# Linear attention: the 1 of elu+1 is added by TensorE in the bank, and VectorE forms elu+1 in one instruction instead of two

### Which function is being tuned?

```python
B, T, D = (1, 256, 128)                      # here x is (2, 1024, 128)
H, DH, DV, DF = (16, 64, 64, 512)
...
def _phi(x):
    return jax.nn.elu(x) + 1.0

def _linear_attention(x, Wq, Wk, Wv, Wo):
    b, t, d = x.shape
    Q = _phi((x @ Wq).reshape(b, t, H, DH)).transpose(0, 2, 1, 3)
    K = _phi((x @ Wk).reshape(b, t, H, DH)).transpose(0, 2, 1, 3)
    V = (x @ Wv).reshape(b, t, H, DV).transpose(0, 2, 1, 3)
    KV = jnp.einsum('bhti,bhtj->bhtij', K, V)
    S = jnp.cumsum(KV, axis=2)
    z = jnp.cumsum(K, axis=2)
    num = jnp.einsum('bhti,bhtij->bhtj', Q, S)
    den = jnp.maximum(jnp.einsum('bhti,bhti->bht', Q, z), EPS_DEN)[..., None]
    out = (num / den).transpose(0, 2, 1, 3).reshape(b, t, H * DV)
    return out @ Wo
```

### Which lines change?

TensorE opens the bank of each key job and each pair job with a matmul of a row of ones by a row of ones (one row deep, 128 x 512 out, bfloat16), which sets the bank to 1, and the projections are added to it. ScalarE takes the exponential with a bias of -1. VectorE writes min(max(x + 1, 1), exp(x)) in one instruction; its separate minimum is gone. GpSimd fills the row of ones and the column of -1 at the start of the stage, and TensorE and ScalarE wait for them once.

```diff
--- before.py
+++ after.py
@@ -2032,6 +2032,8 @@
         z = sb("z", [P, OWN, ZW])
         sim = sb("sim", [PROJ, 4, NE1])
         ones = sb("ones", [PROJ, PROJ])
+        one_row = sb("one_row", [1, BANK], BF16)
+        minus_one = sb("minus_one", [P, 1])
         up = sb("up", [RSUM, D])
         proj = sb("proj", [P, OWN, PROJ])
         proj_sq = sb("proj_sq", [P, OWN, PROJ])
@@ -2052,6 +2054,7 @@
         xnn_ready = sem("xnn_ready")
         xn_ready = sem("xn_ready")
         small_in = sem("small_in")
+        one_ready = sem("one_ready")
         pool_ready = sem("pool_ready")
         squares_ready = sem("squares_ready")
         proj_ready = sem("proj_ready")
@@ -2079,6 +2082,8 @@
         @block.gpsimd
         def _(pool):
 
+            nc.gpsimd.memset(one_row[:, :], 1.0).then_inc(one_ready, 1)
+            nc.gpsimd.memset(minus_one[:, :], -1.0).then_inc(one_ready, 1)
             nc.gpsimd.tensor_copy(v[:, 0:PRIOR, :, LD], G.row("place")[:, PER_BATCH:PER_BATCH + PRIOR].unsqueeze(
                 2).to_broadcast([P, PRIOR, LH])).then_inc(ones_ready, 1)
             nc.gpsimd.memset(v[:, PRIOR:NS, :, LD], 1.0).then_inc(ones_ready, 1)
@@ -2089,6 +2094,7 @@
 
         @block.scalar
         def _(act):
+            act.wait_ge(one_ready, 2)
             for job in order:
                 kind = job[0]
                 if job in exp_jobs:
@@ -2098,7 +2104,8 @@
                     act.wait_ge(done, count(order, job))
                     if n >= 4:
                         act.wait_ge(dve_kept, count(dve_jobs, exp_jobs[n - 4]))
-                    nc.scalar.activation(exps[:, n % 4, :], bank[bank_of(job)][:, :], ACT.Exp).then_inc(exp_ready, 1)
+                    nc.scalar.activation(exps[:, n % 4, :], bank[bank_of(job)][:, :], ACT.Exp, bias=minus_one[:, :]
+                                         ).then_inc(exp_ready, 1)
                 elif kind == "h1":
 
 
@@ -2174,7 +2181,6 @@
                     n = exp_jobs.index(job)
 
                     dve.wait_ge(exp_ready, n + 1)
-                    link(nc.vector.tensor_scalar(exps[:, n % 4, :], exps[:, n % 4, :], 1.0, None, ALU.min))
                     if kind == "k":
                         _kind, t, g = job
 
@@ -2184,7 +2190,7 @@
                     else:
                         m = job[1]
                         dst = qk[:, m // 4, 2 * (m % 4):2 * (m % 4) + 2, :].rearrange("p c t -> p (c t)")
-                    nc.vector.scalar_tensor_tensor(dst, src[:, :], 1.0, exps[:, n % 4, :], ALU.add, ALU.max
+                    nc.vector.scalar_tensor_tensor(dst, src[:, :], 1.0, exps[:, n % 4, :], ALU.max, ALU.min
                                                    ).then_inc(dve_kept, 1)
                 elif kind == "h1":
 
@@ -2287,6 +2293,11 @@
 
         @block.tensor
         def _(pe):
+            def add_one(out):
+
+                nc.tensor.matmul(out[:, :], one_row[:, 0:P], one_row[:, :], start=True, stop=False,
+                                 skip_group_check=True)
+
             def wait_bank(job):
 
                 before = emptied_before(job)
@@ -2295,6 +2306,7 @@
                 elif before is not None:
                     pe.wait_ge(dve_kept, count(dve_jobs, before))
 
+            pe.wait_ge(one_ready, 1)
             for job in order:
                 kind = job[0]
                 if kind != "st" and not (kind == "s" and job[1] % 2):
@@ -2316,20 +2328,23 @@
                     if t == QUAD:
                         pe.wait_ge(dve_kept, count(dve_jobs, ("h1",)))
                     at = MATS1[f"l_{kind}"][0] + g * BANK
+                    if kind == "k":
+                        add_one(out)
                     for m, (i, j) in enumerate(PAIR_TERMS):
                         last = nc.tensor.matmul(out[:, :], G.h1T_pair[:, i, t * P:(t + 1) * P],
-                                                G.qkv_pair[:, j, at:at + BANK], start=(m == 0),
-                                                stop=(m == len(PAIR_TERMS) - 1))
+                                                G.qkv_pair[:, j, at:at + BANK], start=(m == 0 and kind == "v"),
+                                                stop=(m == len(PAIR_TERMS) - 1), skip_group_check=True)
                 elif kind == "qk":
                     m = job[1]
 
                     pe.wait_ge(dve_kept, count(dve_jobs, ("h1",)))
+                    add_one(out)
                     for i in range(2):
                         f = MATS1["l_q" if m < 4 else "l_k"][0] + (2 * (m % 4) + i) * P
                         for k, (x, y) in enumerate(PAIR_TERMS):
                             last = nc.tensor.matmul(out[:, i * OWN_T:(i + 1) * OWN_T], G.qkv_pair[:, x, f:f + P],
-                                                    G.h1T_pair[:, y, own_cols], start=(k == 0),
-                                                    stop=(k == len(PAIR_TERMS) - 1))
+                                                    G.h1T_pair[:, y, own_cols], start=False,
+                                                    stop=(k == len(PAIR_TERMS) - 1), skip_group_check=True)
                 elif kind == "s":
                     a, g, second = job[1] // 4, job[1] // 2 % 2, job[1] % 2
                     if second:
```

### What does the profiler show before the change?

One profiled execution on the slowest core, in us unless ns is written; L12 is line 12 of the kernel. 1 busy time (PEld: TensorE's weight loads), 2 busy tenths in 40 slices (PEclk: granted clock), 3 DMA queues, 4 the chain that ended last, 5 costly groups with the idle time before them and its releaser, 6 DMA issues. The chain is left out here.

```text
span 623.4 us, 14702 instructions; the slowest of 8 cores (618.3 to 623.4 us)
## 1 busy us (share of the span) xinstructions
PE 583.9 (94%) x5522; PEld 361.9 (58%) x5522; DVE 493.4 (79%) x1508; ACT 435.9 (70%) x728; POOL 252.3 (40%) x259
## 2 busy tenths in 40 slices
PE   4899999999999999999999999979998999889996
PEld 2455555445555555555555555457686787468794
DVE  6367888998888888888887577577789999887563
ACT  3855665548787878887878875647978788576613
POOL 4133447950556766765550002261139634110000
PEclk9999999999999999999999999989999999999999
DMA  6312556300544544445432227820192411000000
GB/s 143 114 31 91 209 194 177 92 21 23 158 147 128 159 135 124 123 126 162 140 123 66 65 77 149 153 72 30 22 325 68 136 34 35 1 2 1 2 1 10
DMA packets 66736, 60.26 MB, mean 97 GB/s; under 512 B 20786, under 2 KB 56393, under 8 KB 66537
## 3 DMA queue, kind: packets, MB, share of 16 engines
q1 hardware_dynamic: 66665, 59.32, 32.5%
HBM read 37.40 MB, written 21.46 MB: 94 GB/s over the span
## 5 line engine op out<-in xcount | busy, mean ns | idle before, releaser
L867 ACT ACTIVATE h_probs<-h_b_ps 128x1024 f32<-128x1024 f32 (+7 forms) x256 | 211.0, 838 | 101.9 <-PE h_b_ps L1094 58.5
L1065 PE MATMUL h_a_ps<-ks,q 96*128 96x512 bf16 (+3 forms) x544 | 158.5, 328 | 1.7 <-DVE h_part_max L914 0.9
L914 DVE TENSOR_REDUCE h_part_max<-h_a_ps 128x1 f32<-128x512 f32 (+4 forms) x320 | 151.5, 501 | 7.9 <-PE h_a_ps L1065 7.9
L894 DVE TENSOR_REDUCE h_part_max<-h_a_ps 128x1 f32<-128x512 f32 (+1 forms) x192 | 101.4, 552 | 41.8 <-PE h_a_ps L1068 20.0
L1163 PE MATMUL h_o_ps<-h_probs,vs 128*32 128x256 f32 (+7 forms) x1280 | 112.4, 311 | 0.3
L1103 PE MATMUL h_b_ps<-q,ks 99*128 99x128 bf16 (+2 forms) x448 | 89.8, 287 | 0.0
L1065 PEld LDWEIGHTS h_a_ps<-ks,q 96*128 96x128 bf16 x544 | 47.6, 97 | 66.4 <-DVE h_part_max L914 30.1
L908 DVE CUSTOM_DVE_ANT_0 h_near<-h_a_ps,rel_rows 128x160 f32<-128x160 f32 (+2 forms) x160 | 48.6, 304 | 17.6 <-PE h_a_ps L1065 17.6
L1658 DVE TENSOR_TENSOR e_mid_pair<-e_mid,e_mid_pair 128x512 fp32r<-128x512 f32 x64 | 55.6, 913 | 6.0 <-ACT e_mid_pair L1543 5.4
L1163 PEld LDWEIGHTS h_o_ps<-h_probs,vs 128*32 128x32 f32 x1280 | 46.4, 109 | 20.3 <-ACT h_probs L867 8.6
L1092 PE MATMUL h_b_ps<-q,ks 99*128 99x512 bf16 (+1 forms) x192 | 52.9, 332 | 4.7 <-DMA q<-h_neg_maxT 3.5
(11 more groups left out here) (347 smaller groups left out, 1056.0 us busy)
## 6 DMA issues: line engine op xcount, KB each, us to landing
rel_rows<-rel SPq DMA_DIRECT2D x16, 768.0 KB, 4.8
window<-h_win SPq DMA_DIRECT2D x16, 768.0 KB, 3.6
rel<-by_distance SPq DMA_DIRECT2D x8, 520.0 KB, 4.0
e_w<-in_exp_w SPq DMA_DIRECT2D x16, 256.0 KB, 4.1
by_distance<-gates SPq DMA_DIRECT2D x8, 512.0 KB, 4.1
by_distance<-window SPq DMA_DIRECT2D x8, 504.0 KB, 5.6
by_distance<-in_mats SPq DMA_DIRECT2D x1, 2647.5 KB, 14.4
split<-h_win SPq DMA_DIRECT2D x3, 768.0 KB, 4.0
```

The lines of the kernel that those rows point to most:

```text
L867: nc.scalar.activation(probs[:, j, lo:S], b_ps[j % 2][:, lo:S], ACT.Exp).then_inc(exp_done, 1)
L894: last = nc.vector.tensor_reduce(parts[:, hf:hf + 1], ps[:, 0:hi - lo], AX.X, ALU.max)
L914: last = nc.vector.tensor_reduce(parts[:, part:part + 1], ps[:, a - lo:b - lo], AX.X, ALU.max)
L1065: last = nc.tensor.matmul(ps[:, a - lo:b - lo], lhs, ks[0:AROWS, u, kind, a:b], start=(m == 0), stop=False, skip_group_check=True)
```

### How long did it take before?

| | before |
|---|---|
| median of 3 runs (lowest to highest) | 628.74 us (627.73 to 631.57) |
| the profiled execution's own time | 625.07 us |
| span of its slowest core (all cores: 618.3 to 623.4) | 623.4 us |
| TensorE matmul busy | 583.9 us (94%) |
| TensorE weight load busy | 361.9 us (58%) |
| VectorE busy | 493.4 us (79%) |
| ScalarE busy | 435.9 us (70%) |
| GpSimd busy | 252.3 us (40%) |

### What was expected?

The prediction took TensorE to bound the kernel where the change acts. Added matmuls 5.3, less 0.8 of waits, plus 0.3 for a later start made 4.8 us, so 628.7 became 633.4 us, range 629.5 to 636.5.

### What happened to the run time?

New time over old: 1.0156, so slower.

The kernel became slower. The ratio of its times to those of the kernel before is 1.0156, with a 95% interval of 1.0100 to 1.0212, which on 628.74 us is 638.5 us, 9.8 us more (6.3 to 13.3). The plain median of its 6 runs, 646.06 us, also holds runs in which the cores of one die ran at a lower clock; the ratio leaves those out. The forecast was 633.4 us, with a range up to 636.5.

A forecast was written before the change was run, and what follows sets the result against it.

The forecast's parts named there:

- TensorE sets the pace and has no holes for more: Linear attention stage: TensorE busy 10.00 us of 560 to 570 us, then 9.16 of ten, so added matmuls lengthen the path.
- the wait for the last key-query pair: TensorE waiting 0.8 us for VectorE's last key-query pair; 0.42 us of it was to come back without the minimum.
- taking the minimum off VectorE gains almost nothing: The 22 minimum instructions on VectorE, 9.3 us, were nearly all slack, since TensorE waited little for what VectorE writes.
- two waits: TensorE's waits for VectorE: some 0.4 us back at the last key-query pair, up to 0.4 at the bank of keys.
- a later start: TensorE and ScalarE start the stage behind two small GpSimd fills, perhaps 0.3 us later.
- the bias on the exponential: ScalarE's exponential keeps its shape; a bias column adds no elements, so no time was counted for it.
- an added matmul costs what the projection of 512 columns does or a little less, 0.22 to 0.26 us: Each of 22 TensorE matmuls, priced from the projection's 0.264 us; 4.8 to 5.8 us in all, on the path.
- the 5.3: Term of the sum for the 22 added matmuls on TensorE, in us, from an estimate of 4.8 to 5.8.
- The way to the other side: Added matmuls slip under weight loads or concealed gaps, TensorE's waits for VectorE shrink: about 627.5 us; no separate chance given.

### Why was the prediction wrong?

**The main cause.** The kernel is slower because each of the 22 added matmuls costs TensorE 0.42 us on a path where it was already all but full, and they cost that much because they are one row deep between neighbours of 128 rows. With all of the change kept but these matmuls, the linear attention stage took 63.90 us, against 64.73 before and 73.19 after (on cores at full clock); the whole kernel was at 0.998 of the time before instead of 1.0156. With the same 1 made by 128 rows of 1/128, still bfloat16, the stage took 68.22 us and the kernel 1.0057 of the time before. So of the 9.3 us that the matmuls cost in the stage, 4.3 are what they cost with 128 rows and 5.0 are their depth.

**That TensorE sets the pace and has no holes for more: right.** Between 560 and 570 us it was busy for the full 10.00 us before and after, at a granted clock of 1.00; in the next ten it had been busy for 9.16, and 0.8 us of that idle time was the wait for the last key-query pair that the forecast counted by itself. After the change ScalarE idled 16.2 us in front of its exponentials instead of 10.6, and VectorE idled more in front of what it makes of them.

**That taking the minimum off VectorE gains almost nothing: right.** It took 9.3 us off VectorE. The forecast gave back 0.8 us at two waits and took 0.3 for a later start, a gain of 0.5; with the added matmuls left out the stage gained 0.8 us, though TensorE's first wait was up to 0.5 us longer (1.5 instead of 1.0). The wait for the last key-query pair fell from 0.8 to 0.5 us, where the forecast had it fall by 0.42. It put the bias on the exponential at nothing, as a bias column adds no elements; that missed. An exponential took 688 ns instead of 599, 2.0 us for the 22, and the gain of 0.8 us shows that this lay off the path.

**That an added matmul costs what the projection of 512 columns does or a little less, 0.22 to 0.26 us: wrong, and this is the step that failed.** It measured 0.42. The forecast priced it by its columns, as one more projection, and did not ask whether it would overlap its neighbours as a projection does. The projections' 0.25 us is the price of a matmul whose weights load under the one before. Around the row of ones that overlap stops on both sides: the weight-load engine idles 0.36 us ahead of it and 0.23 us behind it, so a key job (three projection matmuls, now with the added one) went from 0.75 to 1.21 us. The type is not the reason. A single row in fp32r made the key job 1.32 us, worse, as its weights take 0.18 us to load instead of 0.09 and nothing hides that time; 128 rows in fp32r made the stage 68.9 us, 0.23 us for each matmul, inside the forecast's estimate, and in bfloat16 it was 0.20, just below it. And it is not the number of rows left unused: 64 rows gave 1.21 us for the key job and 73.3 us for the stage, just what one row gave. What happens between 64 and 128 rows was not measured.

The trace of the kernel before held a sign of this, though not its price. Its score matmuls are 64 rows deep and stand among matmuls of 128. Behind six projections their first weight load waits 0.58 us and the first matmul 0.19 us, for nothing that the profile names:

```profile
587.50 1.00 PEld L2344 LDWEIGHTS l_bank<-l_qk 64*128 64x128 f32 x16 [0.58 <-issue]
```

```profile
587.53 1.16 PE L2344 MATMUL l_bank<-l_qk 64*128 64x128 f32 x16 [0.19 <-issue]
```

The Trainium skill's page TensorEngine Tiling (Array Packing), section Key Properties, says that changing the tiling mode, not merely the tile, drains TensorE. If a matmul of 64 rows or fewer counts there as another mode than one of 128, each of the 22 matmuls changes the mode twice. The traces agree with that: one and 64 rows both pay, 128 rows do not, and the loads wait on either side, 0.36 and 0.23 us. They do not show the mode or the drain itself, only the gaps and the price.

**What was not foreseen: the clock.** On five of eight cores of the profile after, the granted clock averaged 0.67 to 0.80 over five microseconds soon after the start of the stage, that is, it was at 1.2 instead of 2.4 GHz for part of them, and the stage took 74.75 us instead of 73.19. On each of these five TensorE had stood idle for 1.5 us at the start, waiting for GpSimd to fill the row of ones, where its wait was 1.0 us before. With one more matmul in front of that wait the idle time was 1.0 us and the clock stayed at 1.00 on all eight cores, in one profile. Idle time alone is not enough: without the one-row matmuls, or with 128 rows, 17 of 24 cores idled 1.5 to 1.7 us and none fell; with 64 rows seven of eight idled 1.7 us and three fell; and two cores of the kernel after idled 1.5 us and stayed at 1.00. What decides between them stays open.

How much of the kernel's loss this makes is not shown either. The 9.8 us have an interval of 6.3 to 13.3, which holds both the 8.5 us of the stage at full clock and the 10.0 us with the clock. In the profiled execution the slowest core ran the stage at full clock and lost 5.0 us ahead of it, in code that the change does not touch. And with the clock kept up by the one more matmul the whole kernel was no faster, at 1.0192 of the time before.

**The size.** Forecast: 5.3 - 0.8 + 0.3 = 4.8 us. Measured in the stage: 9.3 - 0.8 = 8.5 us at full clock, and 10.0 on the cores where it fell. The mis-sized term is the 5.3, the 22 added matmuls, which measured 9.3. (22 x 0.26 makes 5.7, not 5.8, and 628.7 and 4.8 make 633.5, not 633.4; nothing hangs on it.) The way to the other side, added matmuls that slip under weight loads, was the reverse of what happened: they kept weight loads from slipping under them.

### What carries over to other kernels?

Price an added matmul by what it does to the overlap with its neighbours, not by its columns alone: in a stream of 128-row matmuls, one of 1 or 64 rows cost 0.42 us where one of 128 rows cost 0.20. If a constant has to be set in a bank in such a stream, pad the contraction to 128 rows with scaled weights; here even that was no gain, 1.0057 of the time before. Look in the trace for places where the depth of the matmuls changes, and at the weight loads there. And look for the engine that is full before moving work to it: 9.3 us taken off VectorE, which had slack, were worth 0.8 us.

### What did the runs show of the hardware that was not expected?

- A matmul of 1 or of 64 rows between matmuls of 128 rows stops the early weight load on both sides: idle 0.36 us ahead and 0.23 us behind, 0.20 to 0.22 us more for each than with 128 rows.
- With 128 rows in bfloat16 between fp32r projections, the gap ahead of the added load was 0.28 us and there was none behind it; the key job took 0.93 us, as long as with fp32r and no gap. The change of type moved the load but cost nothing.
- A 128 x 128 bfloat16 weight load took 95 ns, one of 1 x 128 90 ns; in fp32r both took 0.18 to 0.19 us. The depth does not shorten the load.
- The exponential of 128 x 512 took 688 ns with a bias column and 599 ns without, 89 ns more. The Trainium skill's page ScalarE: Activation LUTs, section What ACT_TABLE_LOAD costs, gives about 93 ns for each such pointer operand, and the trace agrees. It did not lie on the path.
- After 1.5 to 1.7 us of idle TensorE, instead of 1.0, and then matmuls of 1 or 64 rows among those of 128, the granted clock was 0.66 to 0.80 over five microseconds on 5 of 8 cores (one row, bfloat16), 7 of 8 (one row, fp32r) and 3 of 8 (64 rows), and the stage 1.4 to 1.6 us longer on them. Other cores with the same idle time stayed at 1.00.
